# A graph network's edge rows: TensorE fetches 3 of 16 blocks instead of 4, GpSimd 13, and the one-hots are stored as float32

## The chip, the cores and the metric

The kernel runs on one core of one Trainium2 chip. The metric is the device time of one execution in microseconds (us). Of the kernel before there are three timed runs and one profiled execution.

## The reference

The graph has 6250 nodes with 64 channels and 200,000 edges, sorted by destination. Three attention layers (GATv2, 4 heads of 16 channels) are followed by one layer that sums edge messages, with a batch normalization behind it. Cut to what matters:

```
def _gatv2_layer(x, src, dst, Wl, Wr, a, b):          # three times
    xl = (x @ Wl).reshape(N, H, O);  xr = (x @ Wr).reshape(N, H, O)
    s = leaky_relu(xl[src] + xr[dst], 0.2)
    e = einsum('eho,ho->eh', s, a)
    ex = exp(e - segment_max(e, dst)[dst])
    alpha = ex / (segment_sum(ex, dst)[dst] + 1e-16)
    return segment_sum(xl[src] * alpha[:, :, None], dst).reshape(N, H * O) + b

ea = edge_attr @ W_edge.T + b_edge                    # then the edge pass
agg = segment_sum(relu(x[src] + ea), dst)
h = relu(batchnorm((x + agg) @ W1.T + b1)) @ W2.T + b2
```

What costs time is `xl[src]`: for every edge the row of its source node has to be fetched, 200,000 rows of 68 floats in each layer.

## The kernel before, in words

The edges are cut into 128 runs of 1568, one for each partition, and a run into 98 turns of 16 edges. One turn therefore handles 16 blocks of 128 edges. There are four passes of 98 turns: three attention layers and the edge pass. Between passes node tables are computed, `marks` are scattered, and node rows are gathered back.

The rows of the source nodes come in two ways. GpSimd gathers 12 blocks (`turn_gathers`, line 454): one indirect DMA for each block, 128 rows of 272 bytes from `xl_table` into `xl`, double-buffered by `k`. It waits for `s_used[k]` (VectorE has done `v_g` of that buffer's last turn, line 1091; in the edge pass, line 1207) and `s_idx[k]` (the indices are there). TensorE fetches the other 4 blocks (`pe_gather`, line 518): the table lies in SBUF as two float32r parts whose sum is exact, and a one-hot matrix for 7 groups of nodes picks from it; a block takes 14 matmuls of 476 columns. Blocks 0 and 1 are share 0, blocks 2 and 3 share 1 (`SHARES`). VectorE then selects among 7 candidates with three predicated copies a share (`select_rows`, line 998), and ScalarE copies the rows into `xl` (`rows_copied`, line 630).

The one-hots depend on the edges alone. In layer 1 VectorE builds them in bf16 with 7 compares a turn (`build_one_hot`, line 985) in `staged`, SyncE's queue stores them to `hots` in HBM, and ScalarE widens them from `staged` to float32r in `hot` (`widen`, line 653). In layers 2 and 3 and in the edge pass SyncE loads the bf16 one-hots into `staged` and ScalarE widens them again.

The order on each engine is the order in which its code is written; engines meet at semaphores. A turn of VectorE in a layer: sum with the destination's row (line 1065), leaky part (1068), reduction (1070), four small steps, selection of share 0 for the next turn, `v_g` (1091), in layer 1 the compares (995), the scan of the destination rows (1030, 1035), selection of share 1, and the scan of the weighted sums (1042), which writes `s_run`. ScalarE's `hand_out` (line 667) copies `s_run` into `turn_out`; the scan waits for that (`s_out`, line 1039). `tables_out` and `attention_loads` (lines 380 and 356) are SyncE's loads around and inside a pass. `hot` lies in the place of `hot_f`, which holds the node rows and `XL` between the passes.

Of the kernel before, what the change touches and what calls it, by code (L numbers as in the profile page):

```python
# [44 lines left out]
SHARES = ((0, 2), (2, 4))  # L45
# [27 lines left out]
def build(nc, t):  # L73
    with ExitStack() as ctx:
# [18 lines left out]
        hots = nc.dram_tensor("hots", (TURNS, P, HOT), BF16, kind="Internal").ap()  # L93
# [15 lines left out]
        with ExitStack() as early:  # L109
            hot_f = [early.enter_context(nc.sbuf_tensor(f"sb_hot_f{k}", [P, HOT], F32)) for k in range(2)]  # L110
            wide = early.enter_context(nc.sbuf_tensor("sb_wide", [P, 2 * NB + 256], F32))
        hot = [sb(f"hot{k}", [P, GB, EC], F32R) for k in range(2)]
# [184 lines left out]
        def _(sp):  # L297
# [54 lines left out]
            def load_hot(turn, k):  # L352
                sp.dma_start(staged[k].rearrange("p m e -> p (m e)"),
                             hots[bass.ds(turn, 1)].rearrange("a p e -> (a p) e")).then_inc(s_hot_in[k], 16)

            def attention_loads(turn_all, use, ahead, k, fresh, last):

                if not last:
                    sp.wait_ge(s_xr, turn_all + 1)
                    load_mark(ahead, k)  # L360
                sp.wait_ge(s_xl[k], (use + 1) * (16 * GD))
                load_idx(ahead, k)
                if fresh:
                    if not last:
                        sp.wait_ge(s_hot[k], use + 2)
                        sp.sem_inc(s_passed, 1)
                        store_hot(ahead, k)
                else:
                    sp.wait_ge(s_wide[1], turn_all + 1)
                    sp.sem_inc(s_passed, 1)  # L370
                    load_hot(ahead, k)

            def store_hot(turn, k):
                sp.dma_start(hots[bass.ds(turn, 1)].rearrange("a p e -> (a p) e"), staged[k].rearrange("p m e -> p (m e)")).then_inc(s_hot_out[k], 16)
# [5 lines left out]
            def tables_out(l):  # L380
                for g in range(GROUPS):
                    sl = slice(g * GB, (g + 1) * GB)
                    sp.wait_ge(s_xlxr, l * GROUPS + (g + 1))
                    sp.dma_start(xl_table.rearrange("(p b) c -> p b c", p=P)[:, sl, :], XL[:, sl, :]).then_inc(s_tab_l, 16)
                    sp.dma_start(xr_table.rearrange("(p b) c -> p b c", p=P)[:, sl, :], XR[:, sl, :]).then_inc(s_tab_r, 16)
                sp.wait_ge(s_marked, (l + 1) * (16 * B))
                sp.sem_inc(s_passed, 1)
                for k in range(2):
                    sp.dma_start(mark[:, k].rearrange("p g c -> p (g c)"),
                                 marks_runs[:, k * (G * C):(k + 1) * (G * C)]).then_inc(s_mark[k], 16)  # L390

            tables_out(0)
            for k in range(2):
                sp.wait_ge(s_hot[k], 1)
                store_hot(k, k)
# [42 lines left out]
        def _(pool):  # L438
# [22 lines left out]
            with pool.Fori(0, LAYERS) as l:  # L461
# [48 lines left out]
        def _(pe):  # L510
# [19 lines left out]
            def attention_layer(l):  # L530
# [32 lines left out]
            with pe.Fori(0, LAYERS) as l:  # L563
                attention_layer(l)
# [4 lines left out]
            with pe.Fori(0, PAIRS) as i:  # L569
                for k in range(2):  # L570
                    for q in range(len(SHARES)):
                        pe.wait_ge(s_wide[q], 2 * i + (LAYERS * TURNS + k + 1))
                        pe.sem_inc(s_passed, 1)
                        pe_gather(2 * i + (LAYERS * TURNS + k), q, k)
# [39 lines left out]
        def _(act):  # L614
# [76 lines left out]
            def attention_turn(l, i, k, first=False, second=False, last=False, fresh=False, widened=True):  # L691
# [43 lines left out]
            def attention_layer(l, fresh):  # L735
                for g in range(GROUPS):
# [16 lines left out]
                if fresh:  # L753
                    act.wait_ge(s_filled, 16 * (4 + J // B))
                    widen(s_hot, 1, 0, 0)
                else:
                    widen(s_hot_in, (l - 1) * (PAIRS * 16) + 16, l * TURNS, 0)
                act.wait_ge(s_parts, (l + 1) * GROUPS)
                act.sem_inc(s_passed, 1)
                act.wait_ge(s_tab_l, (l + 1) * (16 * GROUPS))  # L760
                act.sem_inc(s_passed, 1)
                if fresh:
                    widen(s_hot, 1, 0, 1)
                else:
                    widen(s_hot_in, (l - 1) * (PAIRS * 16) + 16, l * TURNS, 1)
# [7 lines left out]
                attention_turn(l, PAIRS - 1, 0, widened=False)  # L773
# [19 lines left out]
            def linear_turn(i, k, first=False, last=False):  # L793
# [54 lines left out]
        def _(dve):  # L848
# [463 lines left out]
```

## Time and profile before

| | |
|---|---|
| median of 3 runs (lowest, highest) | 7107.36 us (7105.95, 7107.63) |
| profiled execution: time, span | 7108.55 us, 7106.7 us |
| TensorE matmuls: busy, share | 5496.2 us, 77% |
| VectorE | 5029.5 us, 71% |
| ScalarE | 4614.4 us, 65% |
| GpSimd | 4853.7 us, 68% |
| mean granted TensorE clock | 0.905 |
| mean DMA rate | 143 GB/s |

The shares are averages over four passes and the work between them, so none of them says which engine sets a pass. GpSimd's busy time leaves out the time between two of its instructions, which the profile calls "issue" where the engine waited for nothing that can be seen. Line numbers are those of the kernel before; line 616 is the helper of all of ScalarE's copies, line 440 that of all gathers.

### The profile page before, as it was taken

How to read it: one execution, taken by the hardware profiler on the slowest of the kernel's cores; microseconds unless marked ns; L12 is line 12 of the kernel's file. 1: busy time of each engine (PE TensorE's matmuls, PEld its weight loads, DVE VectorE, ACT ScalarE, POOL GpSimd, SP SyncE). 2: the span in 40 equal slices, each digit the busy share in tenths (PEclk: the TensorE clock that was granted, in tenths of full speed). 3: DMA queues.
4: the chain of work that ended last, by engine and by line, in shares of the span. 5: the costliest groups of instructions: out<-in, count | busy, mean ns of one | idle time of the engine just before them, and what ended most of it. 6: DMA issues, size and time to landing. Idle time of an engine off the chain costs nothing.

```text
span 7106.7 us, 91913 instructions
## 1 busy us (share of the span) xinstructions
PE 5496.2 (77%) x22976; PEld 4559.1 (64%) x22976; DVE 5029.5 (71%) x7373; ACT 4614.4 (65%) x6093; POOL 4853.7 (68%) x5111
## 2 busy tenths in 40 slices
PE   0578878878738888888855888888882999999995
PEld 0466666666627777777644767776771777777773
DVE  6588888888828888888865888888885434433442
ACT  0477777777727777777754777777772555555553
POOL 2666666666567777777757777777774777777774
PEclk9988898988859999999977999999996999999996
DMA  8345444444425445554533455545542444444441
GB/s 344 108 150 155 147 152 154 147 153 152 145 64 158 153 153 158 159 153 153 158 112 100 153 156 158 155 153 156 161 153 61 129 132 132 134 135 132 128 134 44
DMA packets 419825, 1018.62 MB, mean 143 GB/s; under 512 B 162514, under 2 KB 195268, under 8 KB 415446
## 3 DMA queue, kind: packets, MB, share of 16 engines
q1 hardware_dynamic: 194242, 560.85, 22.9%
q0 software_dynamic: 164208, 181.25, 14.1%
q10 hardware_dynamic: 61348, 276.27, 9.5%
q14 instruction: 23, 0.19, 0.0%
q8 instruction: 4, 0.07, 0.0%
HBM read 633.43 MB, written 384.49 MB: 143 GB/s over the span
## 4 chain that ended last, share of the span: by engine, by line
issue 25%; DVE 24%; ACT 22%; PE 18%; POOL 5%; ACTq 2%; DMA 2%; DVEq 1%; SPq 0%; POOLq 0%
PE pG L525 18%; DVE sb_s_run L1042 8%; ACT sb_turn_out L616 7%; ACT sb_v_in L616 6%; ACT sb_hot L616 5%; DVE pG L1008 5%; DVE pG L1011 4%; DVE sb_wide L995 3%; POOL sb_hot_f L440 3%; POOL marks L444 2%; DVE sb_s L1207 2%; ACT pB L686 1%; DVE pG L1014 1%; DVE sb_XR L949 1%; ACTq L672 1%
## 5 line engine op out<-in xcount | busy, mean ns | idle before, releaser
L525 PE MATMUL pG<-sb_xl_parts,sb_hot 128*128 128x476 f32 x21952 | 5160.6, 398 | 1195.1 <-ACT sb_hot L616 980.8
L440 POOL DMA_INDIRECT sb_xl<-xl_table,sb_idx x4704 | 4458.1, 948 | 1822.8 <-issue 1417.0
L525 PEld LDWEIGHTS pG<-sb_xl_parts,sb_hot 128*128 128x128 f32 x21952 | 4360.6, 200 | 2035.6 <-issue 1376.0
L616 ACT ACTIVATE sb_hot<-sb_wide 128x1792 fp32r<-128x1792 bf16 x784 | 1288.0, 1691 | 320.2 <-ACT sb_turn_out L616 222.3
L1008 DVE COPY_PREDICATED pG<-sb_pick_turn,pG 128x408 f32<-128x408 int32 x784 | 455.4, 581 | 1160.7 <-ACT sb_pick_turn L616 1012.7
L1042 DVE TENSOR_TENSOR_SCAN sb_s_run<-pB,sb_v_in 128x544 f32<-128x544 f32 (+1 forms) x784 | 1008.7, 1328 | 10.3 <-ACT sb_turn_out L616 10.0
L616 ACT ACTIVATE sb_turn_out<-sb_s_run 128x1088 f32<-128x1088 f32 (+1 forms) x392 | 832.2, 2123 | 8.8 <-DVE sb_s_run L1042 8.8
L616 ACT ACTIVATE sb_xl<-pG 128x136 f32<-128x136 f32 (+2 forms) x826 | 238.9, 292 | 780.9 <-DVE pG L1014 699.4
L1035 DVE TENSOR_TENSOR_SCAN pB<-sb_same_c,pB 128x1024 f32<-128x1024 f32 x294 | 674.8, 2295 | 10.1
L616 ACT ACTIVATE sb_v_in<-sb_v_g 128x1024 f32<-128x1024 f32 x291 | 599.5, 2060 | 0.0
L616 ACT ACTIVATE pB<-sb_mark 128x960 f32<-128x960 f32 x294 | 562.7, 1914 | 55.4 <-ACT sb_xr_carry L616 53.8
L1011 DVE COPY_PREDICATED pG<-sb_pick_turn,pG 128x272 f32<-128x272 int32 x784 | 350.1, 447 | 118.5 <-DVE pG L1008 88.2
L1068 DVE SCALAR_TENSOR_TENSOR sb_lr<-sb_s,pB 128x1024 f32<-128x1024 f32 x294 | 359.1, 1221 | 98.6 <-ACT pB L686 98.4
L616 ACT ACTIVATE sb_same_c<-sb_same 128x960 f32 (+1 forms) x294 | 303.8, 1033 | 161.6 <-DVE sb_xr_carry L1109 109.7
L616 ACT ACTIVATE sb_turn_out<-sb_m_run 128x64 f32<-128x64 f32 x294 | 93.0, 316 | 485.9 <-DVE sb_s_run L1042 484.1
L1070 DVE TENSOR_REDUCE sb_e_in<-sb_lr 128x64 f32<-128x1024 f32 x294 | 359.2, 1222 | 10.0
L1091 DVE TENSOR_TENSOR sb_v_g<-sb_xl,pB 128x1024 f32<-128x1024 f32 x291 | 353.7, 1215 | 0.2 <-issue 0.2
L1065 DVE TENSOR_TENSOR sb_s<-sb_xl,pB 128x1024 f32<-128x1024 f32 x294 | 351.4, 1195 | 3.2 <-ACT sb_xl L616 3.2
L1014 DVE COPY_PREDICATED pG<-sb_pick_turn,pG 128x136 f32<-128x136 int32 x784 | 238.5, 304 | 114.1
L806 ACT ACTIVATE sb_v_in<-sb_s 128x1024 f32<-128x1024 f32 x98 | 201.2, 2054 | 14.5 <-DVE sb_s L1207 1.6
L995 DVE TENSOR_SCALAR sb_wide<-sb_wide,sb_code_no 128x512 bf16<-128x512 int16 x686 | 202.9, 368 | 3.4 <-DMA sb_wide<-codes 3.4
L536 PE MATMUL pG<-sb_ident,sb_h 128*64 128x128 f32 x147 | 35.3, 418 | 214.5 <-DVE sb_h L871 140.4
(201 smaller groups left out, 2600.0 us busy)
## 6 DMA issues: line engine op xcount, KB each, us to landing
sb_wide<-hots SPq DMA_DIRECT2D x294, 896.0 KB
state_rows<-sb_turn_out ACTq DMA_DIRECT2D x294, 576.0 KB
sb_mark<-marks SPq DMA_DIRECT2D x294, 512.0 KB
hots<-sb_wide SPq DMA_DIRECT2D x98, 896.0 KB, 5.1
sb_xl<-xl_table,sb_idx POOLq DMA_INDIRECT x4704
marks<-sb_hot_f ACTq DMA_DIRECT2D x32, 1568.0 KB
agg_rows<-sb_turn_out ACTq DMA_DIRECT2D x98, 512.0 KB
sb_wide<-codes SPq DMA_DIRECT2D x98, 128.0 KB, 6.1
```

The costliest lines, as they stand in the source:

```text
L440: return pool.indirect_dma_start(out=dst, out_offset=None, in_=table, in_offset=bass.IndirectOffsetOnAxis(ap=index, axis=0))
L525: product = pe.matmul(pG[:, a, 0:GB * TW], hot[k][:, m, a * P:(a + 1) * P], xl_part[part][:, m * GB * TW:(m + 1) * GB * TW], start=(m == 0 ...
L616: return act.activation(out, in_, ACT.Copy)
L995: ins = ts(staged[k][:, m, :], code[k], code_no[:, m:m + 1], None, ALU.is_equal)
L1008: dve.copy_predicated(rows[:, :, 0:3 * TW], over(mask[0], 3 * TW), rows[:, :, 4 * TW:7 * TW]).then_inc(s_pick, 1)
L1011: dve.copy_predicated(rows[:, :, 0:2 * TW], over(mask[1], 2 * TW), rows[:, :, 2 * TW:4 * TW]).then_inc(s_pick, 1)
L1035: dve.tensor_tensor_scan(xr_flat, same_c[:].rearrange(flat3), xr_flat, 0.0, ALU.mult, ALU.add).then_inc(s_xr, 1)
L1042: ins = dve.tensor_tensor_scan(s_run[:, lo:hi, :].rearrange(flat3), factors[:, 0:n], v_in[:, lo:hi, :].rearrange(flat3), 0.0, ALU.mult, AL ...
L1065: tt(s[:], xl[:, k, :, 0:C], xr.rearrange("p c g -> p g c"), ALU.add).then_inc(s_added, 1)
L1068: done(dve.scalar_tensor_tensor(out=lr[:], in0=s[:], scalar=0.0, in1=blocks(a_turn, G), op0=ALU.max, op1=ALU.mult)); last()
L1070: done(red(e_turn.rearrange("p h g -> p g h"), lr[:].rearrange("p g (h o) -> p g h o", h=H), AX.X, ALU.add)); last()
L1091: tt(v_g[:].rearrange("p g (h o) -> p g h o", h=H), xl_heads, weights, ALU.mult).then_inc(s_used[k], 1)
```

## The change

- TensorE fetches 3 blocks (share 1 has one block), GpSimd 13.
- The widened float32 one-hots are stored (`hot_raw`, the float32 view of `hot`), and in layers 2 and 3 and the edge pass they are loaded straight into `hot`; ScalarE widens in layer 1 only. A turn's one-hots are 1344 KB in HBM instead of 896 KB.
- Where the one-hots are loaded, TensorE waits for the load (`s_hot_in`) instead of ScalarE's widening, and the load waits until TensorE has finished with the buffer (`s_pg[1]`).
- In layer 1 each share is widened at its own place in ScalarE's turn: share 0 right behind `rows_copied` of share 0, share 1 behind `hand_out`. The widening waits for the store of the buffer's last one-hots; VectorE's compares no longer do.

```
-SHARES = ((0, 2), (2, 4))
+SHARES = ((0, 2), (2, 3))
...
-        hots = nc.dram_tensor("hots", (TURNS, P, HOT), BF16, kind="Internal").ap()
+        hots = nc.dram_tensor("hots", (TURNS, P, HOT), F32, kind="Internal").ap()
...
-        hot = [sb(f"hot{k}", [P, GB, EC], F32R) for k in range(2)]
+        hot_flat = [sb(f"hot{k}", [P, max(HOT, B * ROW)], F32R)[:, 0:HOT] for k in range(2)]
+        hot = [hot_flat[k].rearrange("p (m e) -> p m e", m=GB) for k in range(2)]
+        hot_raw = [hot_flat[k].bitcast(F32) for k in range(2)]
...
             def load_hot(turn, k):
-                sp.dma_start(staged[k].rearrange("p m e -> p (m e)"),
+                sp.dma_start(hot_raw[k],
                              hots[bass.ds(turn, 1)].rearrange("a p e -> (a p) e")).then_inc(s_hot_in[k], 16)
...
                 if fresh:
                     if not last:
-                        sp.wait_ge(s_hot[k], use + 2)
+                        sp.wait_ge(s_wide[1], turn_all + 3)
                         sp.sem_inc(s_passed, 1)
                         store_hot(ahead, k)
-                else:
-                    sp.wait_ge(s_wide[1], turn_all + 1)
+                elif not last:
+                    sp.wait_ge(s_pg[1], turn_all + 1)
                     sp.sem_inc(s_passed, 1)
                     load_hot(ahead, k)
...
+                if not fresh:
+                    load_hot(0, 0)
+                    sp.wait_ge(s_parts, (l + 1) * GROUPS)
+                    sp.sem_inc(s_passed, 1)
+                    sp.wait_ge(s_tab_l, (l + 1) * (16 * GROUPS))
+                    sp.sem_inc(s_passed, 1)
+                    load_hot(1, 1)
...
                 with pe.Fori(0, PAIRS) as i:
                     for k in range(2):
+                        if not first:
+                            pe.wait_ge(s_hot_in[k], (l * PAIRS + i) * 16 - (PAIRS - 1) * 16)
+                            pe.sem_inc(s_passed, 1)
                         for q in range(len(SHARES)):
-                            pe.wait_ge(s_wide[q], l * TURNS + 2 * i + (k + 1))
-                            pe.sem_inc(s_passed, 1)
+                            if first:
+                                pe.wait_ge(s_wide[q], 2 * i + (k + 1))
+                                pe.sem_inc(s_passed, 1)
                             pe_gather(l * TURNS + 2 * i + k, q, k)
...
-            def widen(ready, filled, used, k):
-
-                act.wait_ge(ready[k], filled)
+            def widen(built, used, k, q, stored=None):
+
+                act.wait_ge(s_hot[k], built)
+                if stored is not None:
+                    act.wait_ge(s_hot_out[k], stored)
+                act.wait_ge(s_pg[q], used)
                 act.sem_inc(s_passed, 1)
-                for q, (lo, hi) in enumerate(SHARES):
-                    act.wait_ge(s_pg[q], used)
-                    act.sem_inc(s_passed, 1)
-                    copy(hot[k][:, :, lo * P:hi * P], staged[k][:, :, lo * P:hi * P]).then_inc(s_wide[q], 1)
+                lo, hi = SHARES[q]
+                copy(hot[k][:, :, lo * P:hi * P], staged[k][:, :, lo * P:hi * P]).then_inc(s_wide[q], 1)
...
                     rows_copied(turn_all + 2, use + k, 0, 1 - k)
+                    if fresh:
+                        widen(i + 2, turn_all + 1, k, 0, stored=(i + 1) * 16)
                     copy(e_in[:, 0, :, 0:1], m_run[:, k, :, G:G1])
                     spread_neg(turn + 1)
...
                 if not last:
-                    if widened and fresh:
-                        widen(s_hot, i + 2, turn_all + 1, k)
-                    elif widened:
-                        widen(s_hot_in, (l * PAIRS + i) * 16 - (PAIRS - 2) * 16, turn_all + 1, k)
+                    if fresh:
+                        widen(i + 2, turn_all + 1, k, 1, stored=(i + 1) * 16)
                     rows_copied(turn_all + 2, use + k, 1, 1 - k)
...
             def linear_turn(i, k, first=False):
...
-                if not last:
-                    widen(s_hot_in, i * 16 + ((LAYERS - 1) * PAIRS + 2) * 16, turn_all + 1, k)
...
             def build_one_hot(built, k, widened=None):
-
-                dve.wait_ge(s_hot_out[k], built * 16)
-                dve.sem_inc(s_passed, 1)
```

GpSimd's loop over the turns of a layer, two turns (k = 0 and 1), before:

```order
L471 ISA
L456 ISA [waits xl_used0]
L440 DMA sb_xl<-xl_table,sb_idx 128x68 [waits idx_in0]
L440 DMA sb_xl<-xl_table,sb_idx 128x68 x11
L440 DMA sb_xl<-xl_table,sb_idx 128x68 [waits xl_used1,idx_in1]
L440 DMA sb_xl<-xl_table,sb_idx 128x68 x11
```

And after:

```order
L484 ISA
L469 ISA [waits xl_used0]
L453 DMA sb_xl<-xl_table,sb_idx 128x68 [waits idx_in0]
L453 DMA sb_xl<-xl_table,sb_idx 128x68 x12
L453 DMA sb_xl<-xl_table,sb_idx 128x68 [waits xl_used1,idx_in1]
L453 DMA sb_xl<-xl_table,sb_idx 128x68 x12
```

Each turn has one gather more, behind the same two waits.

ScalarE's loop of layer 1, from the copy of share 0's rows (`sb_xl<-pG`) to that of share 1's; `sb_hot<-sb_wide` is a widening, `sb_turn_out<-sb_s_run` is `hand_out`. Before:

```order
L616 ACTIVATE sb_xl<-pG 128x136 [waits xl_used1,rows_selected0]
L616 ACTIVATE sb_e_in<-sb_m_run 128x4
L616 ISA
L616 ACTIVATE sb_neg_h<-sb_neg 128x68
L616 ACTIVATE sb_turn_out<-sb_s_run 128x16x68 [waits sums_scanned]
L672 ISA [waits turn_out_ready]
L672 DMA state_rows<-sb_turn_out 128x1152
L655 REGISTER_ALU
L616 ACTIVATE sb_hot<-sb_wide 128x7x256 [waits one_hot_built0,pe_gathered0]
L616 ACTIVATE sb_hot<-sb_wide 128x7x256 [waits pe_gathered1]
L616 ACTIVATE sb_xl<-pG 128x136 [waits xl_used1,rows_selected1]
```

And after:

```order
L635 ACTIVATE sb_xl<-pG 128x136 [waits xl_used1,rows_selected0]
L674 REGISTER_ALU
L635 ACTIVATE sb_hot<-sb_wide 128x7x256 [waits pe_gathered0,one_hot_built0,one_hot_stored0]
L635 ACTIVATE sb_e_in<-sb_m_run 128x4
L635 ISA
L635 ACTIVATE sb_neg_h<-sb_neg 128x68
L635 ACTIVATE sb_turn_out<-sb_s_run 128x16x68 [waits sums_scanned]
L692 ISA [waits turn_out_ready]
L692 DMA state_rows<-sb_turn_out 128x1152
L635 ACTIVATE sb_hot<-sb_wide 128x7x128 [waits pe_gathered1,one_hot_built0,one_hot_stored0]
L635 ACTIVATE sb_xl<-pG 128x68 [waits xl_used1,rows_selected1]
```

Share 0's widening, with its wait for the compares, has moved ahead of `hand_out`; share 1's stands where both stood.

## Rows read from the trace of the kernel before

**Rows 1.** Waits, 5800 to 6800 us (edge pass): total, times, longest.

```profile
DVE pG L1008 <- ACT sb_pick_turn L616: 559.2, 66, 8.6
POOL sb_xl L440 <- issue: 245.8, 788, 0.5
POOL sb_xl L440 <- DVEq L1209: 2.7, 9, 0.3
```

**Rows 2.** The page's costliest groups: busy, mean ns, idle before, releasers.

```profile
L440 POOL DMA_INDIRECT sb_xl<-xl_table,sb_idx x4704 | 4458.1, 948 | 1822.8 <-issue 1417.0
```

**Rows 3.** Groups of instructions by line, GpSimd: node rows between passes.

```profile
L440 POOL DMA_INDIRECT sb_hot_f<-state_rows,sb_last_edge x147 | 139.5, 949 | 50.0 <-issue 43.9 <-DMA state_rows<-sb_mend,sb_mend_row 6.1
```

**Rows 4.** Timeline of GpSimd: start, duration, instruction, idle before; ends of passes.

```profile
257.89 0.96 POOL L440 DMA_INDIRECT sb_xl<-xl_table,sb_idx  x1 [0.30 <-issue]
...
1964.06 0.94 POOL L440 DMA_INDIRECT sb_local<-state_rows,sb_run_row  x1 [28.81 <-DMA state_rows<-sb_turn_out]
...
2098.07 0.96 POOL L440 DMA_INDIRECT sb_xl<-xl_table,sb_idx  x1 [0.30 <-issue]
...
3669.58 0.94 POOL L440 DMA_INDIRECT sb_local<-state_rows,sb_run_row  x1 [28.06 <-DMA state_rows<-sb_turn_out]
...
3804.05 0.96 POOL L440 DMA_INDIRECT sb_xl<-xl_table,sb_idx  x1 [0.30 <-issue]
...
5376.29 0.94 POOL L440 DMA_INDIRECT sb_local<-state_rows,sb_run_row  x1 [28.08 <-DMA state_rows<-sb_turn_out]
...
5482.46 1.16 POOL L440 DMA_INDIRECT sb_xl<-xl_table,sb_idx  x1 [36.70 <-issue]
...
6985.29 0.94 POOL L440 DMA_INDIRECT sb_local<-agg_rows,sb_run_row  x1 [24.54 <-DMA agg_rows<-sb_turn_out]
```

**Rows 5.** Waits, 2400 to 3500 us (layer 2).

```profile
POOL sb_xl L440 <- DVE sb_v_g L1091: 64.9, 44, 1.7
```

**Rows 6.** Timeline of VectorE: last turn's first sum, layer 2 and edge pass.

```profile
3648.58 1.19 DVE L1065 TENSOR_TENSOR sb_s<-sb_xl,pB 128x1024 f32<-128x1024 f32 x1
...
6972.14 1.20 DVE L1207 TENSOR_TENSOR sb_s<-sb_xl,pB 128x1024 f32<-128x1024 f32 x1
```

**Rows 7.** The page's DMA issues: count, KB each, median us to landing.

```profile
hots<-sb_wide SPq DMA_DIRECT2D x98, 896.0 KB, 5.1
sb_hot_f<-agg_rows,sb_last_edge POOLq DMA_INDIRECT x49, 2.4
```

**Rows 8.** Timeline, half a turn of layer 1.

```profile
1008.31 0.28 ACT L616 ACTIVATE sb_xl<-pG 128x136 f32<-128x136 f32 x1 [0.90 <-DVE pG L1014]
...
1008.74 2.15 ACT L616 ACTIVATE sb_turn_out<-sb_s_run 128x1088 f32<-128x1088 f32 x1
1009.31 2.06 DVE L995 TENSOR_SCALAR sb_wide<-sb_wide,sb_code_no 128x512 bf16<-128x512 int16 x7
...
1011.30 0.27 DVE L1030 SCALAR_TENSOR_TENSOR pB<-sb_xr_carry,sb_same,sb_mark 128x64 f32<-128x64 f32 x1
...
1011.66 3.29 ACT L616 ACTIVATE sb_hot<-sb_wide 128x1792 fp32r<-128x1792 bf16 x2 [0.77 <-DVE sb_wide L995]
...
1013.81 0.56 DVE L1008 COPY_PREDICATED pG<-sb_pick_turn,pG 128x408 f32<-128x408 int32 x1
...
1015.12 0.30 DVE L1014 COPY_PREDICATED pG<-sb_pick_turn,pG 128x136 f32<-128x136 int32 x1
...
1015.33 2.60 DVE L1042 TENSOR_TENSOR_SCAN sb_s_run<-pB,sb_v_in 128x612 f32<-128x612 f32 x2
```

**Rows 9.** Timeline of TensorE: two turns of layer 2, first of the edge pass.

```profile
3014.94 13.91 PE L525 MATMUL pG<-sb_xl_parts,sb_hot 128*128 128x476 f32 x56 [3.74 <-ACT sb_hot L616]
...
3030.19 12.35 PE L525 MATMUL pG<-sb_xl_parts,sb_hot 128*128 128x476 f32 x56 [1.33 <-ACT sb_hot L616]
...
5486.39 13.93 PE L525 MATMUL pG<-sb_xl_parts,sb_hot 128*128 128x476 f32 x56 [111.15 <-DVE sb_xl_parts L1023]
```

**Rows 10.** Busy time by window: PE, PEld, DVE, ACT, POOL, PEclk, DMA, GB/s.

```profile
3016.00:3017.00 1.00, 1.00 (x4) 0.81 (x4) 1.00 (x2) 0.41 (x2) 0.69 (x2) 0.50 1.16 319
```

More of the change, by code:

```diff
@@ L109, in build @@
         with ExitStack() as early:
-            hot_f = [early.enter_context(nc.sbuf_tensor(f"sb_hot_f{k}", [P, HOT], F32)) for k in range(2)]
+            hot_f = [early.enter_context(nc.sbuf_tensor(f"sb_hot_f{k}", [P, max(HOT, B * ROW)], F32)) for k in range(2)]
             wide = early.enter_context(nc.sbuf_tensor("sb_wide", [P, 2 * NB + 256], F32))
-        hot = [sb(f"hot{k}", [P, GB, EC], F32R) for k in range(2)]
+        hot_flat = [sb(f"hot{k}", [P, max(HOT, B * ROW)], F32R)[:, 0:HOT] for k in range(2)]
+        hot = [hot_flat[k].rearrange("p (m e) -> p m e", m=GB) for k in range(2)]
+        hot_raw = [hot_flat[k].bitcast(F32) for k in range(2)]
         xl_parts = sb("xl_parts", [P, PARTS, B * TW], F32R)
@@ L373, in store_hot @@
             def store_hot(turn, k):
-                sp.dma_start(hots[bass.ds(turn, 1)].rearrange("a p e -> (a p) e"), staged[k].rearrange("p m e -> p (m e)")).then_inc(s_hot_out[k], 16)
+                sp.dma_start(hots[bass.ds(turn, 1)].rearrange("a p e -> (a p) e"), hot_raw[k]).then_inc(s_hot_out[k], 16)
             def load_code(turn, k):
@@ L378, in load_code, with tables_out @@
                              ).then_inc(s_code[k], 16)
-            def tables_out(l):
+            def tables_out(l, fresh=False):
                 for g in range(GROUPS):
@@ L390, in tables_out @@
                                  marks_runs[:, k * (G * C):(k + 1) * (G * C)]).then_inc(s_mark[k], 16)
-            tables_out(0)
+            tables_out(0, fresh=True)
             for k in range(2):
-                sp.wait_ge(s_hot[k], 1)
+                sp.wait_ge(s_wide[1], k + 1)
                 store_hot(k, k)
@@ L405, in _ @@
                 sp.wait_ge(s_hot_out[k], 16 * PAIRS)
-                sp.wait_ge(s_wide[1], TURNS - 1 + k)
-                load_hot(k, k)
             with sp.Fori(1, LAYERS) as l:
@@ L418, in _ @@
                 sp.dma_start(attr[:, k, :], t["attr_t"][k]).then_inc(s_attr[k], 16)
+            load_hot(0, 0)
+            sp.wait_ge(s_parts, (LAYERS + 1) * GROUPS)
+            sp.wait_ge(s_tab_l, 16 * (LAYERS * GROUPS + 1))
+            load_hot(1, 1)
             with sp.Fori(0, PAIRS - 1) as i:
@@ L422, in _ @@
                     load_idx(2 * i + (2 + k), k)
-                    sp.wait_ge(s_wide[1], 2 * i + (LAYERS * TURNS + k + 1))
+                    sp.wait_ge(s_pg[0], 2 * i + (LAYERS * TURNS + k + 1))
+                    sp.sem_inc(s_passed, 1)
+                    sp.wait_ge(s_pg[1], 2 * i + (LAYERS * TURNS + k + 1))
                     load_hot(2 * i + (2 + k), k)
@@ L482, in _ @@
                 pool.sem_inc(s_passed, 1)
+                pool.wait_ge(s_hot_out[0], 16 * PAIRS)
                 for g in range(GROUPS):
@@ L528, in pe_gather, with attention_layer @@
                 product.then_inc(s_pg[q], 1)
-            def attention_layer(l):
+            def attention_layer(l, first):
                 for g in range(GROUPS):
@@ L561, in attention_layer @@
                 pe.transpose(pP[:, 0, P:P + V], rm[0:V, 0:P], ident[0:V, 0:V]).then_inc(s_rback, 1)
-            with pe.Fori(0, LAYERS) as l:
-                attention_layer(l)
+            attention_layer(0, True)
+            with pe.Fori(1, LAYERS) as l:
+                attention_layer(l, False)
             pe.wait_ge(s_wblk, 16 * 8)
@@ L570, in _ @@
                 for k in range(2):
[L571 to L574, printed above, removed]
+                    pe.wait_ge(s_hot_in[k], i * 16 + ((LAYERS - 1) * PAIRS + 1) * 16)
+                    pe.sem_inc(s_passed, 1)
+                    pe_gather(2 * i + (LAYERS * TURNS + k), 0, k)
+                    pe_gather(2 * i + (LAYERS * TURNS + k), 1, k)
                     pe.wait_ge(s_attr[k], (i + 1) * 16)
@@ L689, in sums_carry, with attention_turn @@
                 copy(v_in[:, :, 0:1], s_run[:, :, G:G1])
-            def attention_turn(l, i, k, first=False, second=False, last=False, fresh=False, widened=True):
+            def attention_turn(l, i, k, first=False, second=False, last=False, fresh=False):
                 use = l * PAIRS + i
@@ L728, in attention_turn @@
                 if not last:
-                    if widened and fresh:
-                        widen(s_hot, i + 2, turn_all + 1, k)
-                    elif widened:
-                        widen(s_hot_in, (l * PAIRS + i) * 16 - (PAIRS - 2) * 16, turn_all + 1, k)
+                    if fresh:
+                        widen(i + 2, turn_all + 1, k, 1, stored=(i + 1) * 16)
                     rows_copied(turn_all + 2, use + k, 1, 1 - k)
             def attention_layer(l, fresh):
+                if not fresh:
+                    act.wait_ge(s_hot_out[1], 16 * PAIRS)
                 for g in range(GROUPS):
@@ L754, in attention_layer @@
                     act.wait_ge(s_filled, 16 * (4 + J // B))
[L755 to L765, printed above, removed]
+                    for q in range(len(SHARES)):
+                        widen(1, 0, 0, q)
+                    act.wait_ge(s_parts, GROUPS)
+                    act.wait_ge(s_tab_l, 16 * GROUPS)
+                    for q in range(len(SHARES)):
+                        widen(1, 0, 1, q)
                 for q in range(len(SHARES)):
@@ L772, in attention_layer @@
                         attention_turn(l, i, k, fresh=fresh)
-                attention_turn(l, PAIRS - 1, 0, widened=False)
+                attention_turn(l, PAIRS - 1, 0)
                 attention_turn(l, PAIRS - 1, 1, last=True)
@@ L791, in _, with linear_turn @@
             act.activation(stat[:, 2, :], stat[:, 1, :], ACT.Sqrt).then_inc(s_std, 1)
-            def linear_turn(i, k, first=False, last=False):
+            def linear_turn(i, k, first=False):
                 use = i + LAYERS * PAIRS
@@ L808, in linear_turn @@
                     hand_out_linear(turn_all, (use + k - 1) * 16, turn - 1, 1 - k)
-                if not last:
-                    widen(s_hot_in, i * 16 + ((LAYERS - 1) * PAIRS + 2) * 16, turn_all + 1, k)
-            widen(s_hot_in, (LAYERS - 1) * (PAIRS * 16) + 16, LAYERS * TURNS, 0)
             act.wait_ge(s_gin, 4)
-            act.wait_ge(s_parts, (LAYERS + 1) * GROUPS)
-            act.wait_ge(s_tab_l, 16 * (LAYERS * GROUPS + 1))
-            widen(s_hot_in, (LAYERS - 1) * (PAIRS * 16) + 16, LAYERS * TURNS, 1)
             linear_turn(0, 0, first=True)
             linear_turn(0, 1)
-            with act.Fori(1, PAIRS - 1) as i:
+            with act.Fori(1, PAIRS) as i:
                 for k in range(2):
                     linear_turn(i, k)
-            for k in range(2):
-                linear_turn(PAIRS - 1, k, last=True)
             hand_out_linear((LAYERS + 1) * TURNS, (LAYERS + 1) * (16 * PAIRS) - 16, TURNS - 1, 1)
```

## The prediction

> **What bounds the kernel now.** I read the waits of each of the four passes first, then the instruction timeline of the engine that waits least, then the chain inside one turn. Each pass has 98 turns, and in each turn GpSimd issues 12 row gathers.
>
> The edge pass (the last one) is the clearest. In a stretch of 1000 us there, VectorE waits 559.2 us for ScalarE's mask copy, 66 times or 8.5 us a turn, and that copy stands behind the widening of the one-hots; one would take the widening for the bound [rows 1]. But GpSimd's only large entry there is "issue", 788 times, 245.8 us, 0.31 us each time; it waits for another engine 9 times, 2.7 us in all [rows 1]. It is never kept waiting, so it goes at its own pace. That pace: a gather is busy 948 ns and is followed by 1417.0/4704 = 0.30 us of issue [rows 2]. The same pitch stands where GpSimd has nothing beside it, in the 147 gathers of node rows between the passes: (139.5 + 43.9)/147 = 1.2476 us [rows 3]. Twelve of them are 14.97 us.
>
> How long a pass is I take from GpSimd's timeline: the first gather of the pass, and the gather of `local` behind the pass less the idle time ahead of it, which is the end of the last gather [rows 4]. Layer 1: 1964.06 - 28.81 - 257.89 = 1677.36 us, 17.12 a turn. Layer 2: 1543.45, 15.75 a turn. Layer 3: 1544.16, 15.76. Edge pass: 1478.29, 15.08, only 0.11 above twelve gathers. So the edge pass runs at GpSimd's pace already. Layers 2 and 3 are 0.78 us a turn above it: GpSimd waits there for VectorE's `v_g`, 64.9 us over 1100 us, about 0.9 us a turn [rows 5]. Layer 1, with its one-hots built by VectorE, is 2.1 us above.
>
> **The change part by part.**
>
> *The thirteenth gather.* One instruction of 1.2476 us more in every turn, 4 x 98 of them, on the engine that has no reserve in one pass and 0.78 us in two. The new pace is 15.08 + 1.25 = 16.33 us a turn, 1600.55 us a pass. A pass cannot be shorter than that, whatever else is relieved.
> - Edge pass: 1600.55 - 1478.29 = +122.3. Behind the last gather something is given back: the last turn's sum (line 1207) now starts 6972.14 - 6960.75 = 11.4 us after that gather ends [rows 6], since VectorE is behind; when VectorE waits for the gather, it starts as soon as the rows have landed. An indirect gather lands 2.4 us after issue [rows 7], so I take 2.4 and save 9.0. Term: +113.3.
> - Layers 2 and 3: +57.1 and +56.4. Line 1065 of the last turn starts 3648.58 - 3641.52 = 7.1 us after the last gather ends [rows 6]; 4.7 saved in each. Term: +104.1.
>
> *What is relieved.* ScalarE's widening (two copies, 3.29 us a turn [rows 8]) goes in layers 2, 3 and in the edge pass; TensorE does 42 matmuls instead of 56; VectorE's second selection has one block instead of two. All of that shortens a chain that now takes at most 15.76 us, and 16.33 us is longer. I value it at nothing; the gathers hide it. If the gathers were not there, it would be the rival "gathers are cheap" below.
>
> *Layer 1.* Its turn is set by VectorE, with no wait for TensorE. Selection: from 0.56 us for 408 elements and 0.30 for 136 [rows 8] an element costs 0.96 ns; half of 408 + 272 + 136 saves 0.39 us. The seven compares take 1.99 us up to the next instruction at 512 columns [rows 8]; at 384 they take between 1.49 (all of it scales) and 1.99 (none does); I take 1.6. Together 0.78 us less work a turn. But ScalarE's order changes. Its first widening now stands ahead of `hand_out` (the copy into `turn_out`), and it needs the compares of the same turn. In the timeline the compares end and the widening starts at 1011.66, 0.36 us after line 1030; with 0.39 less it starts at 11.27 (I count from 1000), half of 3.29 takes it to 12.91, two small copies to 13.1, `turn_out` at 2.15 to 15.25. VectorE's next scan (line 1042) overwrites what `turn_out` reads, so it waits; it starts at about 15.4. Now it starts at 15.33 [rows 8]. Behind the waiting scan stand the whole next turn of VectorE, and GpSimd, which waits for its `v_g`. So the 0.78 us is taken back almost to the tenth: +0.1 a turn, +10 us for the pass. Ends: with the compares at 1.49 it is -0.05 a turn, with 1.99 it is +0.45 (+45 us); if the copy were not waited for at all, the turn would fall to the gathers' 16.33, 1600.55 - 1677.36 = -77.
>
> *The one-hots' DMA.* Half as many bytes again (1344 KB for 896). The store of 896 KB lands 5.1 us after issue [rows 7]; 1.5 times that is 7.65 us (the low end is 5.1, if fixed costs rule; the high end twice 7.65, if it shares the engines evenly with the loads of `mark` and the stores of the state). A load for turn t+2 is asked when the gathers of turn t have landed, and its products are read one turn later. TensorE's first share takes 28 x 12.35/56 = 6.2 us plus the slow start below, 7.7; so the load has 16.33 - 7.7 = 8.6 us plus all that VectorE does ahead of its first selection. I take nothing for it.
>
> *TensorE's clock.* After 3.74 us idle, 56 matmuls take 13.91 us; after 1.33 us idle 12.35 [rows 9], with the clock granted at 0.50 (1.2 GHz) one microsecond into the slow burst [rows 10]. Idle time becomes 16.33 - 9.26 - 1.56 = 5.5 us a turn in layers 2 and 3. After 111.15 us idle the first 56 take 13.93 [rows 9], the same 1.56 us more. So each burst of 42 takes 9.26 + 1.56 = 10.8 us, hidden in 16.33. The Trainium skill ("TensorE: Matmul & The Clock Gate", section "HAM oscillation — how this bites in real kernels") warns of this: idle gaps send the array back to the slow clock, and every burst then starts cold. The rows agree on the cold start; were whole bursts cold, the sum would be that of the third rival.
>
> *Sum.* 113.3 + 104.1 + 10 = 227. The profiled execution took 7108.55 us (its span 7106.7, about 2 us around it), 1.2 above the median of 7107.36. 7108.55 + 227 = 7336; I say 7335.
>
> **The rivals.**
> - *Layer 1 falls to the gathers' pace.* For it: VectorE has 0.78 us less to do. Against it: the order on ScalarE. Time: 7335 - 10 - 77 = 7248.
> - *Gathers are cheap, the kernel gets faster.* If part of the 1.25 us were a wait that the change relieves, the relieved chain would set the turns. It decides where the pitch falls under 15.08/13 = 1.16 us. Priced with 0.95 us a gather (the gap gone): thirteen are 12.3 us, the edge pass comes to 15.08 - 2.7 a turn (-270), layers 2 and 3 to 15.75 less the selection's 0.39 (-76), layer 1 +10: 6772. Against it: the same pitch with no engine beside it [rows 3]. The Trainium skill ("DMA: Bandwidth & Descriptors", section "Anatomy of one DMA — SWDGE (gpsimd) path") reads that way: it calls descriptor generation small and puts most of a transfer's fixed cost into the completion, which queues behind nothing. By that rule the thirteenth gather would be nearly free; the trace disagrees, 1.2476 us of issue time each.
> - *TensorE stays at the slow clock.* 42 x 0.2205 x 2 = 18.5 us a turn, 2.2 above the gathers in layers 2 and 3 and 1.4 above layer 1's 17.1: at least 7335 + 196 x 2.2 + 98 x 1.4 = 7900, more with the edge products. Against it: it recovers within each burst.
> - *The load is late.* It costs from about 9 us of landing on, and each further microsecond 3 x 98 = 294 us: 7630 at one. For it: half as many bytes again behind the loads of `mark`. Against it: the slack above.
> - *No change* (7110): the pitch would have to fall about halfway to the second rival's, so that the edge pass loses what layers 2 and 3 win. Nothing in the rows speaks for it.
>
> **How the numbers follow.** The forecast 0.72, layer 1 at the gathers' pace 0.13, the late load 0.06, cheap gathers 0.05, the cold clock 0.02, no change 0.02. The forecast's own range, from layer 1's ends (-15 and +45) and ten microseconds at the pass ends, is 7310 to 7390. The range for 8 in 10 takes in layer 1's other case: 7245 to 7395. A difference of 0.2% (14 us) is about what a measurement of this kernel can tell. Faster 0.05, within 0.2% 0.02, slower 0.93.
>
> **What would show it.** GpSimd with no wait but issue in layers 2, 3 and the edge pass, at 16.3 us a turn there; VectorE waiting for gathers, which it does not do now; in layer 1 turns of 17.1 to 17.3 us with VectorE's sum scan waiting for ScalarE's `turn_out`; TensorE idle 5 to 6 us a turn with a slow start at each burst. It is wrong if GpSimd waits for VectorE in layers 2 and 3, if layer 1 has turns of 16.3 us, or if TensorE waits for the loads of one-hots.

## The result, and the profile after

The changed kernel takes 7285.03 us (median of 8 runs, 7281.39 to 7285.79) against 7106.81 us before (8 runs, 7104.1 to 7108.39): ratio 1.025, 95% interval 1.0239 to 1.0262. It is slower, by 178 us; 7335 was predicted, 7245 to 7395 the range. The profiled execution spans 7283.2 us, 176.5 more than before.

First the page's row of the gathers [rows 2], then rows of waits in layer 1 (500 to 1800 us), in layer 2 (2400 to 3500) and in the edge pass (5800 to 6900): engine, line, what it waited for, us in total, times, longest.

```profile
L453 POOL DMA_INDIRECT sb_xl<-xl_table,sb_idx x5096 | 4816.7, 945 | 1666.3 <-issue 1558.8
```

```profile
POOL sb_xl L453 <- DVE sb_v_g L1097: 78.6, 69, 1.3
DVE sb_s_run L1048 <- ACT sb_turn_out L635: 44.3, 76, 0.7
```

```profile
PE pG L539 <- DMA sb_hot<-hots: 306.1, 62, 6.2
POOL sb_xl L453 <- issue: 268.5, 881, 0.3
DVE sb_s L1071 <- DMA sb_xl<-xl_table,sb_idx: 152.1, 67, 2.5
```

```profile
DVE sb_s L1213 <- DMA sb_xl<-xl_table,sb_idx: 303.8, 68, 5.0
POOL sb_xl L453 <- issue: 266.0, 873, 0.3
POOL sb_xl L453 <- DVEq L1215: 2.7, 9, 0.3
```

The gathers go at the pitch they had, (4816.7 + 1558.8)/5096 = 1.251 us. In layers 2 and 3 GpSimd's wait for VectorE's `v_g` [rows 5] is gone, and VectorE now waits for the gathered rows in every turn, 152.1/67 = 2.3 us; in the edge pass 303.8/68 = 4.5 us. The roles have changed: what waited is waited for. The page's chain of waits, followed back from the last instruction, says the same; before the change and after it, where GpSimd's gathers alone are 46%:

```profile
issue 25%; DVE 24%; ACT 22%; PE 18%; POOL 5%; ACTq 2%; DMA 2%; DVEq 1%; SPq 0%; POOLq 0%
...
POOL 50%; issue 26%; DVE 9%; ACT 8%; DMA 4%; DVEq 0%; PE 0%; POOLq 0%; ACTq 0%; SPq 0%
```

The ends of the passes on GpSimd's timeline (start, duration, instruction, idle before), to be read as [rows 4]:

```profile
258.74 0.97 POOL L453 DMA_INDIRECT sb_xl<-xl_table,sb_idx  x1 [0.30 <-issue]
...
1953.20 0.94 POOL L453 DMA_INDIRECT sb_local<-state_rows,sb_run_row  x1 [27.30 <-DMA state_rows<-sb_turn_out]
...
2087.43 0.96 POOL L453 DMA_INDIRECT sb_xl<-xl_table,sb_idx  x1 [0.30 <-issue]
...
3700.49 0.94 POOL L453 DMA_INDIRECT sb_local<-state_rows,sb_run_row  x1 [21.10 <-DMA state_rows<-sb_turn_out]
...
3834.35 0.96 POOL L453 DMA_INDIRECT sb_xl<-xl_table,sb_idx  x1 [0.30 <-issue]
...
5447.29 0.94 POOL L453 DMA_INDIRECT sb_local<-state_rows,sb_run_row  x1 [21.16 <-DMA state_rows<-sb_turn_out]
...
5554.18 0.94 POOL L453 DMA_INDIRECT sb_xl<-xl_table,sb_idx  x1 [37.52 <-issue]
...
7162.67 0.94 POOL L453 DMA_INDIRECT sb_local<-agg_rows,sb_run_row  x1 [14.85 <-DMA agg_rows<-sb_turn_out]
```

| | before, us (a turn) | after, us (a turn) | difference | idle behind the last gather |
|---|---|---|---|---|
| layer 1 | 1677.36 (17.12) | 1667.16 (17.01) | -10.2 | 28.81 to 27.30 |
| layer 2 | 1543.45 (15.75) | 1591.96 (16.24) | +48.5 | 28.06 to 21.10 |
| layer 3 | 1544.16 (15.76) | 1591.78 (16.24) | +47.6 | 28.08 to 21.16 |
| edge pass | 1478.29 (15.08) | 1593.64 (16.26) | +115.3 | 24.54 to 14.85 |

The differences are +201.2 us, the idle behind the passes gives back 25.1; that is 176.1 of the 176.5.

### The profile page after: what moved, and what is told of

The parts are those of the page before. It is cut to its first block, busy times and chain, and to the rows that moved or that the text cites. A ratio compares the mean times of both kernels' runs of the same rounds, so it can differ in the third digit from the quotient of the medians.

```text
span 7283.2 us, 79560 instructions
## 1 busy us (share of the span) xinstructions
PE 4683.3 (64%) x17488; PEld 3817.8 (52%) x17488; DVE 4860.0 (67%) x7373; ACT 3601.5 (49%) x5505; POOL 5211.5 (72%) x5503
## 4 chain that ended last, share of the span: by engine, by line
POOL 50%; issue 26%; DVE 9%; ACT 8%; DMA 4%; DVEq 0%; PE 0%; POOLq 0%; ACTq 0%; SPq 0%
POOL sb_xl L453 46%; ACT sb_turn_out L635 3%; ACT sb_v_in L635 3%; DVE sb_s_run L1048 3%; POOL sb_hot_f L453 2%; DVE sb_wide L1001 2%; POOL marks L457 2%; DMA sb_xl<-xl_table,sb_idx 2%; DVE sb_XR L958 1%; DMA sb_idx<-src_edges 1%; DVE pG L1014 1%; ACT pB L706 1%; DVE pG L1017 1%; DMA sb_b_all<-b 1%; DMA splitters<-sb_split_s 0%
## 5 line engine op out<-in xcount | busy, mean ns | idle before, releaser
L453 POOL DMA_INDIRECT sb_xl<-xl_table,sb_idx x5096 | 4816.7, 945 | 1666.3 <-issue 1558.8
L539 PE MATMUL pG<-sb_xl_parts,sb_hot 128*128 128x476 f32 x16464 | 4342.2, 430 | 2161.8 <-DMA sb_hot<-hots 968.1
L539 PEld LDWEIGHTS pG<-sb_xl_parts,sb_hot 128*128 128x128 f32 x16464 | 3621.3, 223 | 2922.9 <-issue 2348.5
L1014 DVE COPY_PREDICATED pG<-sb_pick_turn,pG 128x408 f32<-128x408 int32 (+1 forms) x784 | 369.7, 472 | 607.0 <-ACT sb_pick_turn L635 581.7
L635 ACT ACTIVATE sb_xl<-pG 128x136 f32<-128x136 f32 (+3 forms) x826 | 219.2, 268 | 1010.5 <-DVE pG L1020 926.7
L1041 DVE TENSOR_TENSOR_SCAN pB<-sb_same_c,pB 128x1024 f32<-128x1024 f32 x294 | 674.8, 2295 | 10.2
L1071 DVE TENSOR_TENSOR sb_s<-sb_xl,pB 128x1024 f32<-128x1024 f32 x294 | 356.6, 1213 | 464.5 <-DMA sb_xl<-xl_table,sb_idx 463.6
L635 ACT ACTIVATE sb_hot<-sb_wide 128x1792 fp32r<-128x1792 bf16 x196 | 259.1, 1324 | 316.7 <-DVE sb_wide L1001 250.3
L1213 DVE TENSOR_TENSOR sb_s<-sb_xl,pB 128x1024 f32<-128x1024 f32 x98 | 119.7, 1221 | 441.0 <-DMA sb_xl<-xl_table,sb_idx 441.0
L1017 DVE COPY_PREDICATED pG<-sb_pick_turn,pG 128x272 f32<-128x272 int32 (+1 forms) x784 | 294.5, 376 | 124.4 <-DVE pG L1014 101.2
L1020 DVE COPY_PREDICATED pG<-sb_pick_turn,pG 128x136 f32<-128x136 int32 (+1 forms) x784 | 210.5, 269 | 114.4
L457 POOL DMA_INDIRECT marks<-sb_XR,sb_first_edge x147 | 144.8, 985 | 80.2 <-issue 79.9
```

The costliest lines, as they stand in the source:

```text
L453: return pool.indirect_dma_start(out=dst, out_offset=None, in_=table, in_offset=bass.IndirectOffsetOnAxis(ap=index, axis=0))
L457: return pool.indirect_dma_start(out=table, out_offset=bass.IndirectOffsetOnAxis(ap=index, axis=0), in_=src, in_offset=None)
L539: product = pe.matmul(pG[:, a, 0:GB * TW], hot[k][:, m, a * P:(a + 1) * P], xl_part[part][:, m * GB * TW:(m + 1) * GB * TW], start=(m == 0 ...
L635: return act.activation(out, in_, ACT.Copy)
L1014: dve.copy_predicated(rows[:, :, 0:3 * TW], over(mask[0], 3 * TW), rows[:, :, 4 * TW:7 * TW]).then_inc(s_pick, 1)
L1017: dve.copy_predicated(rows[:, :, 0:2 * TW], over(mask[1], 2 * TW), rows[:, :, 2 * TW:4 * TW]).then_inc(s_pick, 1)
```

## The experiments

Each was timed in three rounds beside the kernel before, on one chip with it. The times of passes come from GpSimd's timeline, as above.

### One gather more, nothing else

```
# kernel before
                 for j in blocks:
                     gather(xl[:, k, j, :], xl_table, idx[:, k, j:j + 1]).then_inc(s_xl[k], 16)
+                gather(extra[:, k, :], xl_table, idx[:, k, GD:GD + 1]).then_inc(s_xl[k], 16)
# and 16 * GD becomes 16 * (GD + 1) in the waits for s_xl
```

> The kernel before with one more gather in every turn, whose rows go to a buffer that nothing reads; everything else as before. Theory (the thirteenth gather by itself is the price): layers 2 and 3 and the edge pass go to 16.25 us a turn, layer 1 stays at 17.1, total 7107 + 106 + 82 = 7295 us. Rival (the loss comes from the reshaped one-hots, shares and waits): 7107 to 7150.

Measured: 7294.62 us, ratio 1.0265 (1.0247 to 1.0282). Layer 1 takes 17.13 us a turn, layers 2 and 3 16.27, the edge pass 1596.2 us or 16.29. The waits of layer 2:

```profile
POOL sb_xl L441 <- issue: 247.6, 812, 0.3
DVE sb_s L1067 <- DMA sb_extra<-xl_table,sb_idx: 123.8, 68, 2.2
POOL sb_extra L441 <- issue: 20.7, 68, 0.3
```

VectorE waits for the rows that nobody reads. A gather in every turn, without any of the other edits, costs 187 us (7107.33 before, in the same rounds), more than the 178 by which the change is slower; the other edits together give back about 9. The rival by which the reshaped one-hots, shares and waits are the loss (7107 to 7150) falls. The rival by which gathers are cheap falls: the edge pass became 1596.2 - 1478.29 = 117.9 us longer, 1.20 us for each turn's additional gather. The Trainium skill ("DMA: Bandwidth & Descriptors", section "Anatomy of one DMA — SWDGE (gpsimd) path") calls descriptor generation a small part of a transfer's fixed cost; here a turn pays 1.20 us for one instruction more on the issuing engine, and the measurement decides.

### The split alone

```
# kernel before
-SHARES = ((0, 2), (2, 4))
+SHARES = ((0, 2), (2, 3))
# hot_f and hot keep the size that the node rows need; one-hots stay bf16 and are widened in all passes
```

> The kernel before with only the split changed: TensorE 3 blocks, GpSimd 13, one-hots still stored in bf16 and widened by ScalarE in all four passes. Theory (GpSimd's gathers set the pace; the float32 one-hots and the relief of ScalarE are worth nothing): layers 2, 3 and the edge pass have 16.25 us a turn as in the changed kernel, and layer 1, whose widening still stands behind hand_out, falls from 17.0 to the gathers' pace of 16.3. Total 7285 - 70 = 7215 us. Rival A (the larger one-hot loads and TensorE's new wait for them cost something): below 7190. Rival B (with 13 gathers the relief of ScalarE is needed to reach 16.25): above 7285.

Measured: 7225.46 us, ratio 1.0167 (1.015 to 1.0184), so 60 below the changed kernel and 10 above what the theory expected. Layers 2 and 3 take 16.28 us a turn, the edge pass 1596.18 us: the same as with float32 one-hots to 0.04 us. ScalarE's relief of 3.29 us a turn [rows 8] is worth nothing there, and the larger loads cost nothing that shows. Neither rival's time came. Layer 1 takes 16.45 us a turn instead of 17.01. Its rows of waits (500 to 1800 us) name `v_g` four times only, but the longest "issue" has grown to 0.8 us, which the next experiment takes up:

```profile
POOL sb_xl L440 <- issue: 323.9, 1023, 0.8
ACT sb_turn_out L616 <- DVE sb_s_run L1042: 183.8, 79, 2.4
POOL sb_xl L440 <- DVE sb_v_g L1091: 1.2, 4, 0.3
```

So nearly all that the other edits do to the time, they do in layer 1, and there they cost 55 us.

### Layer 1's order undone

```
# changed kernel, ScalarE's turn of layer 1
                     rows_copied(turn_all + 2, use + k, 0, 1 - k)
-                    if fresh:
-                        widen(i + 2, turn_all + 1, k, 0, stored=(i + 1) * 16)
                     copy(e_in[:, 0, :, 0:1], m_run[:, k, :, G:G1])
...
                     if fresh:
+                        widen(i + 2, turn_all + 1, k, 0, stored=(i + 1) * 16)
                         widen(i + 2, turn_all + 1, k, 1, stored=(i + 1) * 16)
```

> The changed kernel with both shares' widening of layer 1 behind hand_out again, as before the change. Theory (VectorE's scan waits for turn_out, which stands behind share 0's widening, and that takes back what VectorE saved): layer 1 falls from 17.0 us a turn to the gathers' 16.3, total 7285 - 70 = 7215 us. Rival (layer 1 is held by the store of the larger one-hots or by the indices behind it): no change, 7275 to 7295.

Measured: 7227.9 us, ratio 1.0172 (1.0155 to 1.0189): 57 us below the changed kernel. Layer 1 takes 16.44 us a turn; layers 2 and 3 stay at 16.24. The store of the larger one-hots and the indices behind it are the same in both kernels, so they do not hold the turn; the place of one widening does.

What it does is seen in the changed kernel's timeline, some 9 us of a turn of layer 1 (start, duration, engine, line; compare [rows 8]):

```profile
1003.64 0.28 ACT L635 ACTIVATE sb_xl<-pG 128x136 f32<-128x136 f32 x1 [0.91 <-DVE pG L1020]
1004.65 1.70 DVE L1001 TENSOR_SCALAR sb_wide<-sb_wide,sb_code_no 128x384 bf16<-128x384 int16 x7
...
1006.27 0.28 DVE L1036 SCALAR_TENSOR_TENSOR pB<-sb_xr_carry,sb_same,sb_mark 128x64 f32<-128x64 f32 x1
1006.49 1.70 ACT L635 ACTIVATE sb_hot<-sb_wide 128x1792 fp32r<-128x1792 bf16 x1 [2.56 <-DVE sb_wide L1001]
...
1008.34 2.10 ACT L635 ACTIVATE sb_turn_out<-sb_s_run 128x1088 f32<-128x1088 f32 x1
...
1009.74 0.23 DVE L1020 COPY_PREDICATED pG<-sb_pick_turn,pG 128x68 f32<-128x68 int32 x1
...
1010.48 2.61 DVE L1048 TENSOR_TENSOR_SCAN sb_s_run<-pB,sb_v_in 128x612 f32<-128x612 f32 x2 [0.50 <-ACT sb_turn_out L635]
```

ScalarE stands still for 2.56 us until the compares are done, widens, and only then copies `turn_out`; VectorE's last selection ends at 1009.97 and its scan starts when that copy is done, half a microsecond later. Before, the scan followed the selection with no wait (1015.12 + 0.30, scan at 1015.33 in [rows 8]).

One step of the theory did not come: layer 1 does not fall to the gathers' pace. In the kernel with the order undone the other twelve gathers of a turn have the 0.305 us of idle time ahead of them that they have in all passes, but ahead of a turn's first gather there are 0.51 us on average (0.33 to 0.75, turns 21 to 90), and that gather starts 0.81 to 0.87 us after the end of `v_g` in each of them. In the kernel before it is the same 0.81 to 0.87 us. So GpSimd still waits for VectorE there, by about 0.2 us a turn; the rows of waits file so short a wait under "issue".

```profile
1010.88 1.21 DVE L1096 TENSOR_TENSOR sb_v_g<-sb_xl,pB 128x1024 f32<-128x1024 f32 x1
...
1012.96 1.00 POOL L453 DMA_INDIRECT sb_xl<-xl_table,sb_idx  x1 [0.58 <-issue]
```

What sets 16.44 us is VectorE's own work: between 600 and 1700 us its selections take 2.22 us a turn instead of 2.65, and its compares 1.72 us up to the next instruction instead of 1.99. That is 0.70 us less, and the turn is 0.68 shorter than before.

### Twelve gathers, the rest of the change kept

```
# changed kernel
-                        turn_gathers(l * PAIRS + i, k, range(GD))
+                        turn_gathers(l * PAIRS + i, k, range(GD - 1))
# the same in the edge pass; 16 * GD becomes 16 * (GD - 1) in the waits for s_xl,
# and xl is set to zero once at the start, so that the place holds zeros
```

> The changed kernel with 12 gathers a turn: the thirteenth block of rows is fetched by nobody and its place holds old values. Theory: without the thirteenth gather the relief shows; the edge pass goes to 12 gathers, 15.0 us a turn, layers 2 and 3 to VectorE's chain, 15.0 to 15.4, layer 1 stays at 17.0. Total 6970 to 7010 us. Rival (the float32 loads or TensorE's slow clock hold the turns at 16 us anyway): 7200 or more.

Measured: 6918.02 us, ratio 0.9734 (0.9718 to 0.9751). The direction is the theory's, the size is not: 52 us below its lower end. Layers 2 and 3 take 15.02 us a turn, the edge pass 15.04 (1473.89 us), both at twelve gathers' pace; layer 1 stays at 16.96. Part of that is my adding: with 15.0 us a turn in layers 2 and 3 the expected turns themselves give 7285 - 120 - 196 x 1.24 = 6922, not 6970. The rest is the chain of layers 2 and 3, put at 15.0 to 15.4; it is shorter than 15.02. The waits of layer 2 show both engines meeting:

```profile
POOL sb_xl L453 <- issue: 257.1, 843, 0.3
...
DVE sb_s L1072 <- DMA sb_xl<-xl_table,sb_idx: 67.2, 71, 1.6
```

Even so VectorE waits 0.95 us a turn for the gathers. The rival (loads or TensorE's slow clock hold the turns at 16 us) falls.

### Float32 one-hots with the old split

With 12 gathers worth that much, the rest of the change can be kept with TensorE's four blocks, once with both widenings of layer 1 behind `hand_out`, once with share 0's ahead of it as in the change.

```
# changed kernel; the first of the two kernels also has layer 1's order undone, as above
-SHARES = ((0, 2), (2, 3))
+SHARES = ((0, 2), (2, 4))
```

> The changed kernel with the split of before (TensorE 4 blocks, GpSimd 12) and with both widenings of layer 1 behind hand_out as before: what remains of the change is that the one-hots are stored and loaded as float32 and ScalarE widens in layer 1 only. Theory (12 gathers give back the pace, and the widening was on the path of VectorE's and ScalarE's chain in layers 2 and 3): 15.0 to 15.4 us a turn there, 15.0 in the edge pass, layer 1 at 17.1 as before. Total 6965 to 7005 us. Rival (with 56 matmuls the chain through TensorE and the 1792 KB loads hold layers 2 and 3 at 15.7): 7085 to 7100.

Measured, both widenings behind `hand_out`: 6989.78 us, ratio 0.9835 (0.9819 to 0.9852), 1.65% faster than the kernel before, with an interval that leaves out 1, and 4% faster than the changed one. Layers 2 and 3 take 15.23 us a turn, the edge pass 15.04 (1473.4 us), layer 1 17.11. The chain with 56 matmuls is 0.2 us longer than twelve gathers; the rival's 15.7 did not come. The waits of layer 2 (2400 to 3500 us) show how the widening reached VectorE. The first two rows are the kernel before, the others this one:

```profile
PE pG L525 <- ACT sb_hot L616: 175.5, 69, 3.9
DVE pG L1008 <- PE pG L525: 36.0, 43, 1.8
...
PE pG L539 <- ACT sb_xl L635: 158.7, 72, 3.0
DVE pG L1013 <- ACT sb_pick_turn L635: 43.3, 58, 0.8
```

TensorE waited for the widening, and VectorE's selection for TensorE, 36.0 us or 0.51 us a turn. Without the widening TensorE waits for the copy of share 0's rows, and VectorE has no row of waits for TensorE; the turn is 0.52 us shorter.

> The changed kernel with the split of before and nothing else undone: share 0's widening of layer 1 stands ahead of hand_out. Theory: as with both widenings behind hand_out (6965 to 7005 us), but in layer 1 VectorE's scan waits for turn_out, and the seven compares of 512 columns put it back by another 0.4 us: 17.4 us a turn instead of 17.1, so 30 us above that kernel. Rival (the place of the widening only matters with 3 blocks, since 512 columns leave VectorE late anyway): within 5 us of that kernel.

Measured, share 0's widening ahead: 7003.04 us, ratio 0.9854 (0.9838 to 0.9871), 13 us above the other. All of it is layer 1: 1688.37 us against 1676.30, 17.23 a turn against 17.11. The sign is the theory's, its 30 us were more than twice too many. The scan waits for `turn_out` in half of the turns only (500 to 1800 us):

```profile
POOL sb_xl L453 <- DMA sb_idx<-src_edges: 193.4, 75, 3.5
DVE sb_s_run L1048 <- ACT sb_turn_out L635: 9.6, 38, 0.3
```

9.6 us over 75 turns are 0.13 us a turn, where 0.4 was expected, and 0.12 is what the turn is longer. But GpSimd waits in every turn of this kernel for the index load, 2.6 us, which stands on SyncE's queue behind the store of the one-hots. VectorE's rows of waits name no gathered rows there, so late gathers are not shown to hold the turn; no run separates the two.

## Why the prediction was right

- *Reading GpSimd, not VectorE, as the engine that sets the edge pass.* Right. The 8.5 us a turn that VectorE waited for ScalarE's mask [rows 1] were idle time that cost nothing: without the widening ahead of it the pass grew by 115 us, since it is the gathers that count.
- *Edge pass, +113.3.* It was +115.3 - 9.7 = +105.7. *Layers 2 and 3, +104.1.* It was +96.1 - 13.9 = +82.2. The term that was mis-sized is the 0.11 us a turn above the gathers, which I carried from the old edge pass into the new pace, 16.33 us. The turns came to 16.24 and 16.26, 0.02 to 0.04 above 13 x 1.2476 = 16.22. Most of that 0.11 was not GpSimd's own: in the old edge pass the gap ahead of a turn's first gather is 0.39 us on average, in the changed kernel 0.305 like all others (turns 21 to 90). So GpSimd did wait there, by 0.085 us a turn, and the "issue" from which I read that it is never kept waiting hides it. What was counted too much here is 24 us over the three passes. The give-back behind the last gather was mis-sized by another 5: 7.0 and 6.9 us instead of 4.7 each in the layers, 9.7 instead of 9.0 in the edge pass.
- *Layer 1, +10.* It was -10.2, and 1.5 behind it: the sign of this term was wrong, and its 22 us are the second part of the miss. The mechanism is the one described, the scan waits for `turn_out` in every turn (44.3 us, 76 times), and undoing the order gives 57 us. VectorE's work fell by 0.80 us a turn (0.78 predicted), but the wait takes back 44.3/76 = 0.58 and not all of it. The parts: compares 1.62 us up to the next instruction (1.6 taken); the widening 0.22 us behind line 1036 instead of 0.36; `turn_out` 2.10 instead of 2.15, and the scan starts 0.04 behind it instead of 0.15. From the copy of share 0's rows to the scan it is 6.84 us, before 7.02. The gaps were taken too long; the one widening took 1.70 us where half of 3.29 was counted. If the scan did not wait, I let the pass fall to the gathers' floor, 1600.55; without the wait it takes 1611 to 1612, which lies near it, but VectorE's own work sets it.
- *The range.* The forecast's own range was 7310 to 7390, and 7285 lies below it. Its upper end is added wrongly besides: +45 was already the whole term of layer 1 and not an addition to its +10, so it should be 7380. The measured time lies in 7245 to 7395 because that range was stretched for the case that layer 1 runs at the gathers' pace. It does not, its turns are 17.01 us (17.1 to 17.3 forecast); the stretched range holds the result for another reason than the one it was stretched for, which is luck.
- *The load.* 7.65 us to landing was the estimate; in the rows below it is asked at 2836.69 and TensorE starts at 2843.85, 7.16 us later. TensorE does wait for it, which the prediction named as a sign of being wrong. That sign was too strict: for most of the time shown in that row, 306.1 us over 62 turns, TensorE would have waited anyway for the copy of share 0's rows, at 2842.76 and 0.28 us long; the load is the last by 0.8 us here, and by at most 1.5 in layers 2 and 3. And the products are first read at 2857.24, when TensorE has finished.

```profile
2836.69 0.33 SPq L355 DMA_DIRECT2D sb_hot<-hots  x1
...
2842.76 0.28 ACT L635 ACTIVATE sb_xl<-pG 128x136 f32<-128x136 f32 x1 [0.53 <-DVE pG L1020]
2843.85 11.24 PE L539 MATMUL pG<-sb_xl_parts,sb_hot 128*128 128x476 f32 x42 [5.31 <-DMA sb_hot<-hots]
...
2857.24 0.59 DVE L1014 COPY_PREDICATED pG<-sb_pick_turn,pG 128x408 f32<-128x408 int32 x1
```

- *TensorE's clock.* 10.8 us a burst predicted; after 6.11 us idle 42 matmuls took 10.81, with the clock granted at 0.50 (1.2 GHz) between 2829 and 2830 and 1.00 (2.4 GHz) five microseconds later. The mean granted clock fell from 0.905 to 0.810 and cost nothing that shows, as the burst has 16.24 us. The Trainium skill ("TensorE: Matmul & The Clock Gate", section "HAM oscillation — how this bites in real kernels") says that idle gaps let every burst start cold; the trace agrees.

```profile
2827.73 10.81 PE L539 MATMUL pG<-sb_xl_parts,sb_hot 128*128 128x476 f32 x42 [6.11 <-DMA sb_hot<-hots]
```

```profile
2829.00:2830.00 1.00, 1.00 (x4) 0.82 (x3) 1.00 (x2) 0.00 (x0) 0.69 (x2) 0.50 0.10 15
2834.00:2835.00 1.00, 1.00 (x7) 0.86 (x6) 0.00 (x0) 1.00 (x5) 0.69 (x2) 1.00 0.32 68
```

- *The relief valued at nothing.* Right with 13 gathers, as the split alone shows. But it was worth much with 12: of the 117 us by which the fastest kernel that does all the work beats the one before, 102 are layers 2 and 3 (15.75 to 15.23 us a turn), where the widening is no longer there. What lies under a floor has its price as soon as the floor is lowered.

Still open: with four blocks layers 2 and 3 take 15.23 us a turn, 0.2 above the gathers. VectorE no longer waits for TensorE there; its longest row of waits is the one for ScalarE's mask, 43.3 us in 58 turns. Which link sets the turn was not tried.

## What to carry to other kernels

Of two engines that both look bound, the one that waits for nothing but its own issue sets the pace; multiply its instruction's pitch, the gap to the next included, by the count, and no relief elsewhere goes below that. Look at the gap ahead of a turn's first instruction by itself: if it is longer than the others, a short wait is hidden in "issue". Before work is moved onto such an engine, test the move alone; here the split and the storage format were one change, and the good half was hidden under the bad one. An instruction moved forward on an in-order engine takes everything behind it along: look at what the next engine waits for behind it, not at the moved one.

## What the runs showed that I had not expected

That an engine's row of waits can name a transfer although it was the last of two by 0.8 us only. And how far ScalarE's 3.29 us a turn reached into VectorE's turn in layers 2 and 3, although VectorE's waits in the trace named TensorE and ScalarE with less than a microsecond on average (36.0 us in 43 waits, 46.0 in 61): with the widening gone and TensorE's work smaller the chain fell from 15.75 to below 15.02 us, by more than the 0.39 us of selection that VectorE itself was spared.
